# An attention and feed-forward kernel: the barrier ahead of the attention loop is replaced by single waits, and weight work moves into the first steps

## The chip, the cores and the metric

One core of a Trainium2 chip runs one program, written by hand with explicit semaphores. The metric is the device time of one execution in microseconds (us). A difference is called one when it is over 2% of the time before.

## The reference, cut to what matters

The input x has 2 batches of 1024 tokens by 256 features. After a layer norm without gain, xn goes two ways, and out = x + attention(xn) + ffn(xn).

```python
kv_c = xn @ W_kv_down                 # 64 wide latent per token
q_c  = xn @ W_q_down                  # 192 wide
k    = [kv_c @ W_k_nope, rope(kv_c @ W_k_rope)]      # 4 key heads, 128 + 64 wide
q    = [q_c @ W_q_nope, rope(q_c @ W_q_rope)]        # 16 heads
attn = softmax(causal(q @ k.T / sqrt(192)))          # float32, 1024 x 1024 per head
o    = (attn @ (kv_c @ W_v)) @ W_o
ffn  = quant_linear(gelu(quant_linear(xn, w1, b1)), w2, b2)   # 8 bit integers, per-tensor
                                                              # and per-row scales
```

## The kernel before, in words

Each engine (PE is TensorE, ACT ScalarE, DVE VectorE, POOL GpSimd, SP SyncE) runs its own list of instructions strictly in the written order; `wait_ge` holds an engine until a semaphore reaches a value. Float32 products are kept accurate by splitting each operand into a high and a low part (three matmuls for one).

**The prologue** normalises x, transposes it (`turn_xn`), projects it to queries and latents (`down`), splits the results (ACT makes `_hi`, DVE makes `_lo`), makes the rotated keys of the first two chunks, and joins per key head g the query and key weights (`turn_weights`, `join_weights`; `weight_high` on ACT; `weight_low` on DVE for the joined part and on POOL for the rotary part) into `w_split[g % 2]`, which SP stores to DRAM (`store_wq`) and loads head by head into `wq[r]` (`load_wq`). Then come, in this order, the things that the change touches:

- PE: `first_queries(0)` (two chunks of 512 tokens, five matmuls each, into the one PSUM bank `misc`, line 1038 by way of the helper `mm`), 16 transposes of the scaled latents `kv_f` (line 1246), `first_queries(1)`, and 16 products of the value weights and W_o into four banks (`WVO_BANKS`).
- ACT: `both_chunks` copies the queries (line 597), scales `kv_f` (line 632), splits the first query (`query_high`, line 602), copies the latents (`kv_tok`, line 636), splits the value products (`wvo_hi`, line 641), and rounds the feed-forward weights to integers: `weight_integers` scales w1 in eight instructions and w2 in two (line 624) and casts each to bfloat16 (line 628).
- DVE: `latent_powers`, the rotation of the first query (lines 887 to 890), `kv_tok` low parts (line 894), the largest entries per row of w1 and w2 (lines 899 and 900), `wvo_lo` (line 911).
- SP loads w1 and w2 (lines 340 and 342) into the memory of `w_split`, once that is stored.
- Every engine then raises a semaphore `prep_*` and waits for those of the other four (ACT from line 644): **the barrier**. The attention buffers (`q_hi`, `p_src`, `pt`, `o_norm` and others) share memory with prologue buffers; the barrier makes that safe.

**The loop** has 32 steps, one for each (key-head group g, batch b, head r), and a 33rd that finishes. A step has six units of query rows, `UNITS = ((7,), (3,), (6,), (5, 1), (2,), (4, 0))`, row block i having (i + 1) * 128 keys. For unit u PE makes the scores (`scores`); DVE takes the largest of each row (`maxima`, line 848); ACT takes exp twice, to fp16 and to float32 (`exponentials`, lines 662 and 668); DVE subtracts for the low part (`low`, line 856); SP transposes both halves by DMA (`turn_unit`, line 356); one step later PE multiplies them with the latents (`values`), and at the last unit DVE normalises. PE may be three units ahead: `scores(n, u)` waits for the `low` three units back. POOL rotates the query of the next step and splits it (`rotate`, `query_high`, `query_low`, lines 450 to 472).

Between units PE does **extra jobs**, all through the one bank `misc`, each waiting until the one before it is read out (`misc_used`). `misc_of(n)` lists them as (unit, kind, number): `query` makes the query of step n + 2 in two chunks (units 1 and 4), `turn` and `out` the output projection, `ka`/`kb` the rotated keys of a later chunk, `w`/`x` transposes of integer weights and activations (read out by ACT, lines 614, 616 and 612), `xmax` a spread of the largest activation. `EXTRA` places the irregular ones. DVE also has `largest` (line 793, at `LARGEST_AT`) and `round_part` (line 942, at `ROUND_AT`).

After the loop comes the feed-forward part, which the change leaves alone but for the places of its buffers.

Of the kernel before, what the change touches and what calls it, by code (L numbers as in the profile page):

```python
# [20 lines left out]
P = 128  # L21
B, T, D = 2, 1024, 256
H, HKV = 16, 4
# [12 lines left out]
RES = 4  # L36
# [17 lines left out]
WVO_BANKS = (0, 1, 2, 6)  # L54
# [14 lines left out]
EXTRA = {0: [(0, "ka", 2), (2, "kb", 2), (3, "w", 0), (5, "w", 1)],  # L69
# [7 lines left out]
LARGEST_AT = {(0, 3): 0, (0, 5): 1, (1, 1): 2, (1, 3): 3}  # L77
ROUND_AT = {(2, 1): 0, (2, 3): 1, (2, 4): 2, (2, 5): 3}
# [4 lines left out]
def misc_of(n):  # L83

    r, usual = n % REP, []
    if n + 2 < LAST:
        usual += [(1, "query", 0), (4, "query", 1)]
# [21 lines left out]
def build(nc, x, w_kv_down, w_k_nope, w_k_rope, w_v, w_q_down, w_q_nope, w_q_rope, w_o, w1, b1, w2, b2,  # L109
          cos_rows, sin_rows, out):  # L110
    with ExitStack() as ctx:
# [52 lines left out]
        with ExitStack() as upper_rows_of_keys:  # L164
# [12 lines left out]
        wd = sb("wd", [P, 2, QR + LAT], F32, prep)  # L177
        wd_hi = sb("wd_hi", [P, 2, QR + LAT], F32R, prep)
# [35 lines left out]
        att.close()
# [7 lines left out]
        hid = sb("hid", [P, 2, INNER // P, T], F32, ffn)  # L222
        s2_row = sb("s2_row", [P, 2, D], F32, ffn)
        b2_row = sb("b2_row", [P, 2, D], F32, ffn)
        dg = sb("dg", [P, 2, P], F32, ffn)
        hq = sb("hq", [P, INNER // P, CH], BF16, ffn)
        hq2 = sb("hq2", [P, INNER // P, CH], BF16, ffn)
        res = [sb(f"res{i}", [P, 2, D], F32, ffn) for i in range(RES)]
# [8 lines left out]
            prep_pe prep_act prep_dve prep_pool prep_sp  # L237
            score_done max_done hi_done exp_done lo_done pv_done head_read misc_full misc_used
            rotated pool_step qhi_done qlo_done o_hi_done norm_step
# [30 lines left out]
        def _(sp):  # L270
# [58 lines left out]
            for r in range(2):  # L329
                load_wq(r, r)  # L330
            store_wq(1)
            first_keys(0)
            store_wq(2)
            store_wq(3)
            sp.wait_ge(S["down_psum"], 2 * NPART)
            sp.wait_ge(S["wkr_split"], 3)
            sp.wait_ge(S["wqk_psum"], HKV)
            sp.wait_ge(wq_stored[0], 16 * 2)

            sp.dma_start(w1_sb, w1.rearrange("(p t) n -> p t n", p=P)).then_inc(S["w12_in"], 16)  # L340
            sp.wait_ge(wq_stored[1], 16 * 2)
            sp.dma_start(w2_sb, w2.rearrange("(t p) n -> p t n", p=P)).then_inc(S["w12_in"], 16)

            for r in range(2, REP):
                load_wq(r, r)

            sp.sem_inc(S["prep_sp"], 1)
# [1046 lines left out]
```

## Time and profile before

| what | us |
|---|---|
| median of 2 runs (763.39 and 765.48) | 764.44 |
| the profiled execution, own time | 767.12 |
| its span, first to last instruction | 765.3 |
| busy in the span: PE, DVE, ACT, POOL | 637.6, 537.0, 473.0, 450.0 |

The difference between an execution's time and its span lies around the program. Times in rows are counted from the span's start. "PEclk" is the granted clock of TensorE as a share of 2.4 GHz; it has two levels, 1 and 0.5, so that a mean between them says for which share of a stretch it was low. "DMA share" is the mean busy share of the 16 DMA engines. A row of busy time by stage gives the stretch, its length, the busy time of PE, PEld (weight loads of TensorE), DVE, ACT and POOL, each with its count of instructions, then PEclk, DMA share and GB/s.

### The profile page before, as it was taken

The page shows a single profiled execution, that of the slowest core. Times are in us where ns is not written, and L with a number is a line of the kernel's source. Part 1 is how long each engine was busy: PE and PEld are TensorE (multiplying, and loading weights), DVE is VectorE, ACT ScalarE, POOL GpSimd, SP SyncE. Part 2 cuts the span into 40 slices and gives each one's busy share as a digit, 9 for nine tenths or more (in the row PEclk, how much of TensorE's full clock was granted, in tenths as well). Part 3 has the DMA queues.
Part 4 walks back from the last instruction along what each step waited for, and adds up shares of the span by engine and source line. Part 5 has one row for each costly group of instructions (what it writes and reads, how often), then busy time and mean ns, then how long its engine had stood idle before and what let it go on. Part 6 is the DMA issues. An engine that isn't in the chain of part 4 may idle for free.

```text
span 765.3 us, 15787 instructions
## 1 busy us (share of the span) xinstructions
PE 637.6 (83%) x6282; PEld 500.0 (65%) x6282; DVE 537.0 (70%) x826; ACT 473.0 (62%) x728; POOL 450.0 (59%) x239
## 2 busy tenths in 40 slices
PE   8897578767897989898989798979888989896856
PEld 6664356556686767766767686668666767675535
DVE  6748468854576867686777676767776867686796
ACT  3554766555556756665657666756676767565664
POOL 2321573944666487738776766666676768550225
PEclk9785899999999999999999999999999999997989
DMA  9855266776899888868978788878878788677103
GB/s 255 271 193 192 35 111 138 144 147 116 190 157 145 147 158 147 145 121 170 160 147 149 145 129 149 157 142 147 135 142 135 148 135 141 109 141 132 29 0 111
DMA packets 326682, 108.35 MB, mean 142 GB/s; under 512 B 308881, under 2 KB 317649, under 8 KB 326481
## 3 DMA queue, kind: packets, MB, share of 16 engines
q1 hardware_dynamic: 325824, 106.75, 71.2%
q8 instruction: 50, 0.82, 0.5%
q10 hardware_dynamic: 784, 0.59, 0.3%
q14 instruction: 24, 0.19, 0.1%
HBM read 21.30 MB, written 10.49 MB: 42 GB/s over the span
## 4 chain that ended last, share of the span: by engine, by line
PE 45%; DVE 24%; ACT 15%; issue 8%; POOL 5%; DMA 2%; SPq 0%; POOLq 0%; ACTq 0%; DVEq 0%
PE psum L1038 43%; DVE small L848 10%; ACT psum L668 7%; ACT p_src L662 3%; DVE p_src L856 3%; DVE o_lo L874 3%; ACT o_hi L652 2%; DVE hid L1018 1%; DMA pt<-p_src 1%; DVE small L987 1%; DVE o_norm L868 1%; DMA acc<-in_L_attn_x 1%; POOL res L504 1%; DVE acc L743 1%; ACT w_split L624 1%
## 5 line engine op out<-in xcount | busy, mean ns | idle before, releaser
L662 ACT ACTIVATE p_src<-psum,small 128x1024 f16<-128x1024 f32 (+7 forms) x256 | 183.4, 742 | 213.2 <-DVE small L848 213.2
L848 DVE TENSOR_REDUCE small<-psum 128x1 f32<-128x1024 f32 (+7 forms) x256 | 186.9, 751 | 94.0 <-PE psum L1038 94.0
L856 DVE TENSOR_TENSOR p_src<-psum,p_src 128x1024 f16<-128x1024 f32 (+2 forms) x192 | 182.4, 950 | 33.0 <-ACT psum L668 33.0
L1038 PE MATMUL psum<-k_hi,q_hi 128*128 128x512 f32 (+2 forms) x384 | 164.0, 427 | 30.3 <-DVE p_src L856 15.8
L668 ACT ACTIVATE psum<-psum,small 128x1024 f32<-128x1024 f32 (+7 forms) x256 | 178.1, 719 | 0.0
L450 POOL TENSOR_TENSOR q_swap<-q_raw,sin_sb 32x1024 f32<-32x1024 f32 x31 | 74.0, 2387 | 146.7 <-ACT q_raw L597 132.0
L1038 PEld LDWEIGHTS psum<-kv_tok,pt 128*128 128x128 f16 x3456 | 120.4, 100 | 40.0 <-issue 27.8
L1038 PE MATMUL psum<-kv_tok,pt 128*128 128x65 f16 (+1 forms) x3456 | 139.2, 197 | 7.8 <-DMA pt<-p_src 4.3
L1038 PE MATMUL psum<-k_hi,q_lo 128*128 128x512 f32 (+2 forms) x384 | 136.3, 355 | 0.0
L1038 PE MATMUL psum<-k_lo,q_hi 128*128 128x512 f32 (+2 forms) x384 | 136.2, 355 | 0.0
L1038 PEld LDWEIGHTS psum<-k_hi,q_hi 128*128 128x128 f32 x384 | 78.6, 205 | 40.0 <-issue 10.4
L1038 PE MATMUL psum<-qc_hi,wq 128*128 128x512 f32 x128 | 59.3, 464 | 34.9 <-DVE o_lo L874 22.2
L465 POOL TENSOR_TENSOR q_lo<-q_raw,q_hi 128x1024 fp32r<-128x1024 f32 x32 | 76.7, 2397 | 16.4 <-ACT q_hi L602 13.9
L1038 PEld LDWEIGHTS psum<-k_hi,q_lo 128*128 128x128 f32 x384 | 75.7, 197 | 7.8
L1038 PEld LDWEIGHTS psum<-k_lo,q_hi 128*128 128x128 f32 x384 | 76.9, 200 | 2.2
L456 POOL TENSOR_TENSOR q_raw<-q_raw,cos_sb 64x1024 f32<-64x1024 f32 x31 | 74.2, 2393 | 2.4
L459 POOL TENSOR_TENSOR q_raw<-q_raw,q_swap 64x1024 f32<-64x1024 f32 x31 | 73.6, 2374 | 2.4
L453 POOL TENSOR_TENSOR q_swap<-q_raw,sin_sb 32x1024 f32<-32x1024 f32 x31 | 73.3, 2365 | 2.4
L874 DVE TENSOR_TENSOR o_lo<-psum,o_hi 128x512 fp32r<-128x512 f32 x32 | 22.1, 691 | 55.3 <-ACT o_hi L652 55.3
L1038 PE MATMUL psum<-cmask,ident 128*128 128x128 bf16 x256 | 59.9, 234 | 0.0
L1038 PEld LDWEIGHTS psum<-qc_hi,wq 128*128 128x128 f32 x128 | 25.1, 196 | 43.0 <-issue 25.1
L1038 PEld LDWEIGHTS psum<-cmask,ident 128*128 128x128 bf16 x256 | 25.3, 99 | 39.2 <-issue 34.9
(160 smaller groups left out, 927.5 us busy)
## 6 DMA issues: line engine op xcount, KB each, us to landing
pt<-p_src SPq DMA_TRANSPOSE x384, 3.2
wq_split<-w_split SPq DMA_DIRECT2D x4, 1024.0 KB, 5.4
k_rotated<-k_split SPq DMA_DIRECT2D x8, 512.0 KB, 3.5
wq<-wq_split SPq DMA_DIRECT2D x16, 256.0 KB, 4.0
acc<-in_L_attn_x SPq DMA_DIRECT2D x4, 512.0 KB, 7.6
ffn_t<-in_L_attn_W_o SPq DMA_DIRECT2D x1, 2048.0 KB, 20.5
k_hi<-k_rotated SPq DMA_DIRECT2D x8, 256.0 KB, 3.7
k_lo<-k_rotated SPq DMA_DIRECT2D x8, 256.0 KB, 4.6
```

The source lines that it names most:

```text
L450: pool.tensor_tensor(q_swap[0:HR, :], raw[HR:ROPE, :], sin_sb[HR:ROPE, :], ALU.mult)\
L453: pool.tensor_tensor(q_swap[HR:ROPE, :], raw[0:HR, :], sin_sb[0:HR, :], ALU.mult)\
L456: pool.tensor_tensor(raw[0:ROPE, :], raw[0:ROPE, :], cos_sb[0:ROPE, :], ALU.mult)\
L459: pool.tensor_tensor(raw[0:ROPE, :], raw[0:ROPE, :], q_swap[:, :], ALU.add).then_inc(S["pool_step"], 1)
L465: pool.tensor_tensor(q_lo[s % 2][:, :], q_raw[s % 2][:, :], q_hi[n % 2][:, :], ALU.subtract)\
L652: act.activation(o_hi[pair][:, k * CH:(k + 1) * CH], misc[:, :], ACT.Copy).then_inc(S["o_hi_done"], 1)
L662: ins = act.activation(p_src[u][:, 0, at:at + w], psum[:, COLS[i]:COLS[i] + w], ACT.Exp, bias=nb)
L668: ins = act.activation(ps, ps, ACT.Exp, bias=nb)
L848: dve.tensor_reduce(sm["mcol"][:, NT * (n % 2) + i:NT * (n % 2) + i + 1], psum[:, COLS[i]:COLS[i] + (i + 1) * P], AX.X, ALU.max, negate=True)\
L856: dve.tensor_tensor(p_src[u][:, 1, :], psum[:, o:o + WIDE[u]], p_src[u][:, 0, :], ALU.subtract)\
L874: dve.tensor_tensor(o_lo[pair][:, c], misc[:, :], o_hi[pair][:, c], ALU.subtract).then_inc(S["misc_used"], 1)
L1038: ins = pe.matmul(dst, lhs, rhs, start=start, stop=stop, skip_group_check=True)
```

## The change

1. The `prep_*` barrier is gone. Buffers are laid so that what the loop writes first lies over what is dead first, and single waits guard the rest. w1 and w2 get memory of their own beside the loop's buffers.
2. The first two queries are made from `w_split[0]` directly, not from the loaded `wq`: `first_queries(0)` before `turn_xn(2)`, `first_queries(1)` after `down(3)`. Their copies on ACT move to the same places. POOL, not DVE, rotates the first query and splits it, ahead of `weight_low(2)` and `weight_low(3)`. `latent_powers` stands on DVE between `weight_low(2)` and `weight_low(3)`.
3. Value products move to units 0 to 3 of step 0 (PE `join_outputs`, ACT `wvo_high`, DVE `wvo_low` one unit later), over banks 5 and 6; the first eight latent transposes to unit 4 of step 0, the other eight become an extra job `kv` of step 1.
4. SP issues the loads of w1 and w2 after units 2 and 3 of step 0. The row maxima of w1 and w2 move to DVE at units 0 and 2 of step 1; the scaling on ACT behind the exponentials of units 3 and 4 of step 1; the two casts behind unit 5 of step 1 and unit 0 of step 2.
5. Extra jobs move later: those of steps 0, 1, 3 and 4 are spread over steps 0 to 4 as below, with `largest` from steps 0 and 1 to step 2 and `round_part` from step 2 to step 3. The queries of step 1 stand at units 2 and 5.

```diff
-WVO_BANKS = (0, 1, 2, 6)
+WVO_BANKS = (5, 6, 5, 6)
-EXTRA = {0: [(0, "ka", 2), (2, "kb", 2), (3, "w", 0), (5, "w", 1)],
-         1: [(0, "w", 2), (2, "w", 3), (3, "ka", 3), (5, "kb", 3), (5, "xmax", 0)],
-         3: [(3, "x", 0), (5, "x", 1), (5, "x", 2)],
-         4: [(0, "x", 3), (0, "x", 4), (2, "x", 5), (3, "x", 6), (5, "x", 7)],
+EXTRA = {0: [(0, "ka", 2), (2, "kb", 2)],
+         1: [(0, "kv", 1)],
+         2: [(0, "ka", 3), (2, "kb", 3), (3, "w", 0), (5, "w", 1), (5, "xmax", 0)],
+         3: [(3, "w", 2), (5, "w", 3), (5, "x", 0)],
+         4: [(0, "x", 1), (0, "x", 2), (2, "x", 3), (3, "x", 4), (3, "x", 5), (5, "x", 6), (5, "x", 7)],
-LARGEST_AT = {(0, 3): 0, (0, 5): 1, (1, 1): 2, (1, 3): 3}
-ROUND_AT = {(2, 1): 0, (2, 3): 1, (2, 4): 2, (2, 5): 3}
+LARGEST_AT = {(2, 1): 0, (2, 2): 1, (2, 3): 2, (2, 4): 3}
+ROUND_AT = {(3, 0): 0, (3, 2): 1, (3, 4): 2, (3, 5): 3}
 # SP, in turn_unit and the loop
+                elif u == 5:
+                    sp.wait_ge(S["kvt_psum"], 1)
+                        if n == 0 and u in (2, 3):
+                            sp.wait_ge(wq_stored[u - 2], 16 * 2)
+                            (load w1 after unit 2, w2 after unit 3)
 # POOL
+            pool.wait_ge(S["tab_in"], 32)
+            pool.wait_ge(S["wqr_lo"], 2 * 2)
+            rotate(0, 2)
+            pool.wait_ge(S["down_psum"], 2 * NPART)
+            split_query(0)
+            for g in range(2, HKV):
+                weight_low(g)
 # ACT, prologue and loop
             keys_high(1)
+            both_chunks(0)
             xt(2)
...
             down(3)
+            both_chunks(1)
             weight_high(2)
+                if n == 0 and u == 0:
+                    act.wait_ge(S["wqr_lo"], 2 * HKV)
+                    if n == 0 and j < 4:
+                        wvo_high(j)
+                    if n == 0 and j == 4:
+                        act.wait_ge(S["kvt_psum"], 1)
+                        latents_high(0, bank[5])
+                    if (n, j) == (1, 3):
+                        weight_rounded(0, w1_sb, INNER // P)
+                    if (n, j) == (1, 4):
+                        weight_rounded(1, w2_sb, D // P)
+                    if (n, j) == (1, 5):
+                        weight_integers(0, w1_sb, w1q, "w1q_done")
+                    if (n, j) == (2, 0):
+                        weight_integers(1, w2_sb, w2q, "w2q_done")
 # DVE, loop
+                    if n == 0 and 0 < j < 5:
+                        wvo_low(j - 1)
+                    if n == 0 and j == 5:
+                        latents_low(0, bank[5]).then_inc(S["kvt_lo"], 1)
+                    if (n, j) in ((1, 0), (1, 2)):
+                        weight_largest(j // 2)          # waits for both loads
+                    if (n, j) == (1, 1):
+                        latents_low(1, misc[:, :]).then_inc(S["misc_used"], 1)
+                    if (n, j) == (3, 0):
+                        dve.wait_ge(S["w2q_done"], 1)
 # PE, prologue and loop
+            first_queries(0)
             turn_xn(2)
...
             down(3)
+            first_queries(1)
             join_weights(2)
             turn_weights(3)
             join_weights(3)
+                    if n == 0 and j < 4:
+                        join_outputs(j)
+                    if n == 0 and j == 4:
+                        pe.wait_ge(S["wvo_lo_done"], 3)
+                        pe.wait_ge(S["kv_pow"], 1)
+                        turn_latents(bank[5], 0).then_inc(S["kvt_psum"], 1)
+                    if n == 1 and j == 0:
+                        pe.wait_ge(S["ones_set"], 3)
+                        pe.wait_ge(S["wvo_lo_done"], 4)
+                        pe.wait_ge(S["kvt_lo"], 1)
```

## Rows read from the trace of the kernel before

**Rows 1.** Busy time by stage, last stage ahead of the loop
```profile
54.50:83.60 29.10, 16.62 (x69) 10.42 (x68) 17.99 (x24) 17.25 (x27) 2.36 (x1) 0.62 0.36 133
```
**Rows 2.** The chain that ended last, 75 to 80 us (start, us, what)
```profile
76.36 3.19 ACT w_split L624 x8
```
**Rows 3.** Timeline of PE and of DVE, the loop's first instructions
```profile
83.67 0.79 PE L1038 MATMUL psum<-k_hi,q_hi 128*128 128x512 f32 x1 [8.04 <-ACTq L646]
...
86.98 1.23 DVE L848 TENSOR_REDUCE small<-psum 128x1 f32<-128x1024 f32 x1 [9.83 <-PE psum L1038]
```
**Rows 4.** Timeline of PE in the prologue: transposes, weights joined, a query's second chunk
```profile
35.27 3.68 PE L1061 MATMUL psum<-identf,acc 128*128 128x128 f32 x16
...
46.23 2.46 PE L1038 MATMUL psum<-wkv_t,wqn_t 128*128 128x64 f32 x16
...
57.72 0.79 PE L1038 MATMUL psum<-qc_hi,wq 128*128 128x512 f32 x1 [0.69 <-ACT q_raw L597]
```
**Rows 5.** Timeline of ACT and of DVE in the prologue
```profile
47.54 0.58 ACT L535 ACTIVATE kv_f<-psum 64x512 f32<-64x512 f32 x1
...
50.31 0.86 DVE L782 TENSOR_TENSOR w_split<-psum,w_split 64x256 fp32r<-64x256 f32 x2
```
**Rows 6.** Timeline of POOL: first and last instruction of one rotation and split (of six)
```profile
102.62 2.36 POOL L450 TENSOR_TENSOR q_swap<-q_raw,sin_sb 32x1024 f32<-32x1024 f32 x1 [3.87 <-ACT q_raw L597]
...
113.59 2.38 POOL L465 TENSOR_TENSOR q_lo<-q_raw,q_hi 128x1024 fp32r<-128x1024 f32 x1
```
**Rows 7.** Busy time by stage: steps 0 to 4, then step 16
```profile
87.00:106.80 19.80, 15.29 (x97) 10.96 (x97) 14.45 (x18) 12.55 (x19) 15.37 (x8) 0.91 0.54 95
106.80:128.70 21.90, 17.12 (x176) 12.79 (x173) 16.98 (x29) 15.50 (x24) 9.54 (x6) 0.98 0.71 140
128.70:149.00 20.30, 18.07 (x204) 14.80 (x202) 18.13 (x23) 11.65 (x18) 19.50 (x10) 0.86 0.76 144
149.00:176.10 27.10, 17.32 (x147) 13.37 (x146) 13.24 (x22) 14.26 (x23) 15.70 (x8) 0.87 0.60 123
176.10:198.90 22.80, 18.12 (x194) 14.45 (x191) 11.96 (x18) 13.20 (x21) 9.26 (x5) 0.93 0.74 127
...
411.70:426.60 14.90, 13.85 (x171) 10.89 (x168) 11.96 (x20) 11.53 (x19) 13.02 (x7) 1.00 0.82 148
```
**Rows 8.** Groups by line, 67 to 86 us (xcount, busy us, mean ns, idle before)
```profile
L628 ACT ACTIVATE ffn_t<-w_split 128x2048 bf16<-128x2048 f32 x2 | 3.8, 1910 | 0.1
L624 ACT ACTIVATE w_split<-w_split,small 128x256 f32<-128x256 f32 x8 | 3.3, 496 | 0.0
L911 DVE SCALAR_TENSOR_TENSOR wvo_lo<-psum,small,wvo_hi 128x512 fp32r<-128x512 f32 x4 | 3.0, 751 | 0.5 <-DVE small L905 0.2
...
L899 DVE TENSOR_REDUCE small<-w_split 128x8 f32<-128x2048 f32 x1 | 2.3, 2277 | 0.0
...
L624 ACT ACTIVATE w_split<-w_split,small 128x1024 f32<-128x1024 f32 x2 | 2.2, 1132 | 0.0
```
**Rows 9.** Timeline of DVE and PE: unit 3 and end of step 3, step 16's unit 3
```profile
161.69 1.28 DVE L848 TENSOR_REDUCE small<-psum 128x1 f32<-128x768 f32 x2
...
172.50 1.11 PE L1268 MATMUL psum<-identf,acc 128*128 128x128 f32 x4 [3.20 <-ACT ffn_t L612]
...
176.09 1.23 DVE L848 TENSOR_REDUCE small<-psum 128x1 f32<-128x1024 f32 x1 [4.60 <-PE psum L1038]
...
419.18 1.29 DVE L848 TENSOR_REDUCE small<-psum 128x1 f32<-128x768 f32 x2 [0.80 <-PE psum L1038]
```
**Rows 10.** Instructions of lines 793 and 942 (ns min/median/max, first and last start)
```profile
L793 DVE TENSOR_REDUCE small<-acc x4: 1202/1208/1209, 97.3 to 119.9; 128x1 f32<-128x1024 f32 x4
...
L942 DVE TENSOR_SCALAR acc<-acc,small x4: 1152/1325/2787, 133.5 to 146.3; 128x1024 f32<-128x1024 f32 x4
```
**Rows 11.** DMA issues in the prologue and in step 5 (KB each, us to landing)
```profile
w_split<-in_L_ffn_w SPq DMA_DIRECT2D x2, 1024.0 KB, 6.0
...
acc<-in_L_attn_x SPq DMA_DIRECT2D x1, 2048.0 KB, 8.7
```

More of the change, by code:

```diff
@@ L86, in misc_of @@
     if n + 2 < LAST:
-        usual += [(1, "query", 0), (4, "query", 1)]
+        usual += [(2, "query", 0), (5, "query", 1)] if n == 1 else [(1, "query", 0), (4, "query", 1)]
     if n < LAST:
@@ L328, in _ @@
             sp.wait_ge(S["wt_psum"], 1)
-            for r in range(2):
+            sp.wait_ge(S["wd_split"], 2)
+            sp.wait_ge(S["wkr_split"], 3)
+            for r in range(2, REP):
                 load_wq(r, r)
@@ L332, in _ @@
             first_keys(0)
+            for r in range(2):
+                load_wq(r, r)
             store_wq(2)
             store_wq(3)
[L335 to L347, printed above, removed]
             def turn_unit(n, u):
@@ L440, in _, with rotate @@
                 keys_low(n)
-            for g in range(1, HKV):
-                weight_low(g)
-            pool.wait_ge(S["wqr_lo"], 2 * HKV)
+            weight_low(1)
             HR = ROPE // 2
-            def rotate(n, s, used):
-                raw = q_raw[s % 2]
+            def rotate(n, used):
+                raw = q_raw[n % 2]
                 pool.wait_ge(S["misc_used"], used)
@@ L907, in _, with latents_low, weight_largest @@
-            dve.sem_inc(S["w_scaled"], 1)
-            for k in range(4):
+            weight_low(3)
+            def latents_low(k, src):
+                dve.wait_ge(S["kvt_hi"], k + 1)
+                return dve.tensor_tensor(kv_tok[:, 8 * k:8 * k + 8, VC:VC + LAT], src.rearrange("p (t l) -> p t l", l=LAT),
+                                         kv_tok[:, 8 * k:8 * k + 8, 0:LAT], ALU.subtract)
+            def weight_largest(k):
+                dve.wait_ge(S["w12_in"], 32)
+                name = "w1s" if k == 0 else "w2s"
+                chained(dve.tensor_reduce(sm[name], w1_sb if k == 0 else w2_sb, AX.X, ALU.max, apply_absolute_value=True))
+                chained(dve.tensor_scalar(sm[name], sm[name], 1.0 / QMAX, Q_EPS, ALU.mult, ALU.max))
+                chained(dve.reciprocal(sm["r" + name], sm[name]))
+                if k:
+                    dve.sem_inc(S["w_scaled"], 1)
@@ L1169, in first_queries @@
             def first_queries(m):
-                pe.wait_ge(wq_in[m], 16)
                 for k in range(2):
-                    query(0, m, k, 2 * m + k)
+                    query(0, m, k, 2 * m + k, w_split[0][:, m, :, :])
+            pe.wait_ge(S["wqr_lo"], 2)
+            pe.wait_ge(S["wqk_lo"], 3)
+            first_queries(0)
+            turn_xn(2)
+            turn_xn(3)
+            turn_weights(2)
+            down(2)
+            down(3)
+            first_queries(1)
+            join_weights(2)
+            turn_weights(3)
+            join_weights(3)
+            pe.wait_ge(S["wqt_copied"], 2 * HKV)
             def scores(n, u):
```

216 lines of the change are left out of this document (87 added, 129 removed).

## The prediction

> **What bounds the kernel now.** I read the chain that ended last first, then the timeline of each engine from 30 us to the loop's start, then busy time by stage. The reader is to see three things.
>
> First, the barrier costs more than any engine's work. In the last stage ahead of the loop, 29.1 us, PE is busy 16.6, DVE 18.0, ACT 17.3, POOL 2.4, at a mean granted clock of 0.62, so TensorE stood at the lower of its two levels for most of it [rows 1]. The chain ends there in ACT's rounding of the feed-forward weights [rows 2], which nothing needs before the extra jobs `w` of step 0, and PE idles 8.04 us for ACT's line 646, the barrier [rows 3]. The loop's first row maximum starts at 86.98.
>
> Second, a plain step (step 16: two queries, nothing else) takes 14.9 us with PE busy 13.85 at full clock, so in the steady loop PE is the bound. Steps 0 to 4 take 19.8, 21.9, 20.3, 27.1 and 22.8, together 111.9, with no engine full in any [rows 7]: there the extra jobs' waits bound.
>
> Third, those waits have one shape. An extra job is read out by ACT behind the unit's exponentials; a second job of the same unit stops PE until then (3.20 us), and DVE then waits 4.60 for the next step's scores [rows 9].
>
> **The start of the loop.** I follow the new order from 35.3, where PE in both kernels has joined weights 1 and, before, goes on to `turn_xn(2)` [rows 4].
> - `first_queries(0)` is inserted. A chunk at the low clock runs from 57.72 to about 60.2, 2.5 us; 0.69 is lost to ACT's copy between chunks [rows 4]. The second chunk I take at 1.6, as the clock rose here before: 35.3 + 2.5 + 0.7 + 1.6 = 40.1.
> - From `turn_xn(2)` to the end of `down(3)` PE took 35.27 to 46.23, 11.0; the 16 transposes in it took 3.68 and I take 2.3 with the denser stream: 49.8.
> - ACT's copies end 1.9 after `down(3)` (48.12 against 46.23) [rows 4, 5]; behind them the first chunk's copy, 0.6, then the second chunk, 1.3: 53.6. POOL's rotation is beside this: from 41, one rotation and split takes 13.35 (102.62 to 115.97) [rows 6], so the query is split at 54.4; `weight_low(2)` and `(3)` follow ACT and are early.
> - Weights 2 are joined, 2.46: 56.1. ACT's and DVE's splits are 2.4 more (48.87 to 51.17 before, end at [rows 5]), with `turn_weights(3)` behind them: 58.6. Weights 3 are joined, 2.5 to 4 by the clock: 61.8.
> - Scores of unit 0 to their first maximum took 3.3 at the low clock (83.67 to 86.98) [rows 3], 1.7 at full; DVE's own `weight_low(3)` ends no earlier than 64.2. The first maximum comes at 64.6 where it came at 86.98: **-22.4**. All at full clock gives 62.8, all at the low one 67.5.
>
> ACT's scaling of the latents (2 us) ends with that maximum and is hidden by it; if DVE were 1 us earlier it would show.
>
> **Steps 0 to 4.** Nothing of the removed work vanishes; it returns here.
> - Step 0 loses two `w` jobs and two `largest` (1.2 each [rows 10]) and gains 3.0 on DVE for the value products [rows 8], I take as much on ACT (the same four tiles), and 0.6 each for latents. Each unit's cycle (low part, scores three units on, maximum, exponentials) grows by 0.7, but the stall of a `w` before the second query goes. 19.0 (17 to 21).
> - Step 1, units 0 to 2. A plain step takes 7.5 there (411.7 to 419.18 [rows 9]), of which DVE, busy 11.96 of 14.9 [rows 7], works 6.0. Added are two row maxima, 2.28 each [rows 8] and 0.5 of small operations, and 0.65 of latents: 12.2. Ahead of the first, DVE waits for both loads, and behind it stand the maxima of units 1 to 5, so ACT and PE too. SP issues w2 behind the transposes of unit 3, about 16.4 into step 0; a load of 1 MB landed in 6.0 with few DMAs beside, 2 MB in the loop in 8.7 [rows 11]. So it lands at 22.4 to 25.1; DVE stands there at 21. I take a wait of 2.5, near the row of the same load: 14.7.
> - From there to unit 3 of step 2, ACT is the bound. It owes 11.5 of its own [rows 7] and 3.3 + 2.2 + 3.8 of weights [rows 8], 20.8 without a gap, after 1.2 for unit 3's maximum; behind it DVE has the key sum and a `largest`, 1.4: 23.4, against 14.9 in a plain step.
> - The rest of step 2 has a job before the second query and two jobs in unit 5 (`w` 1, `xmax`). Step 3 before had that shape and took 14.4 (161.69 to 176.09), against 7.4 plain [rows 7, 9]; part of it was at the low clock. 13.0.
> - Step 3 keeps its pattern (`w`, `w`, `x` for three `x`) and gets the rounding, four of 1.3 [rows 10]. DVE idles 13.9 of 27.1 there [rows 7], and two of the four stand where DVE would wait for scores; 27.3 (26 to 31).
> - Step 4 has seven `x` for five. A second job in unit 5 costs the 3.2 of [rows 9]; the one in unit 3 shares the stall that is there. 26.0 (25 to 29).
>
> Sum: 19.0 + 14.7 + 23.4 + 13.0 + 27.3 + 26.0 = 123.4 against 111.9: **+11.5**. Nothing from step 5 on changes. Net -10.9: of the profiled execution's 767.12 (span 765.3 and 1.8 around it) 756.2 stay. The median of the runs is 2.7 lower, 764.44; the difference carries over: **753.5**.
>
> For the rounding in step 3, the row of 2.79 among three of 1.15 to 1.42 [rows 10] is one that ran while POOL worked. The Trainium skill (SBUF — State Buffer, Who interferes with whom) says why: a `tensor_scalar` in a two-port mode and a GpSimd instruction exclude each other for the whole of an instruction. By it all four could wait out a POOL instruction, 2.8 each, and step 3 would be 31; three of four rows did not, so I stay at 27.3.
>
> **Rivals.**
> - *The added work hides.* In steps 1 and 2 DVE is busy 35.1 and ACT 27.2 of 42.2 [rows 7]; if the new work fell into the gaps, as steps that are not full allow, only step 4 would grow: -22.4 - 1 + 4 = -19.4, **745**. For it: no engine is over 90% there. Against: the order in each queue is fixed, and ACT's weight work stands in one block of 20.8 with PE only three units ahead. Chance 0.20.
> - *The wait for w2 is long.* If the load shares the DMA engines evenly with the transposes (busy 0.54 of step 0 [rows 7]), 6.0 becomes 13, DVE waits 8.4 and not 2.5, and the gain is 5.0: **759**. From 13.4 us of waiting on, the whole gain is gone. Against: 2 MB landed in 8.7 in the loop [rows 11]. Chance 0.10. The Trainium skill (DMA: Bandwidth & Descriptors, Issuing engines are not separate DMA queues) has that rule: all DMAs end on the same 16 engines and interleave.
> - *Slower: the clock.* Steps 0 to 4 feed PE thinly. At the low clock a plain step's 13.85 us of PE becomes 27.7. Were steps 0 to 4 granted only 1.2 GHz, they would take five times some 29, 145 and not 123.4, and the time would be **775**; it decides from 10.9 us more, about half of them low. For it: 0.62 ahead of the loop [rows 1]. Against: 0.86 to 0.98 in steps 0 to 4 [rows 7]. Chance 0.06.
> - *The start is held elsewhere,* by POOL. The split query is due at about 61.8 and comes at 54.4; POOL would have to be late by 7 before it counts, by 18 to undo the gain: **764**. Chance 0.05.
>
> **Numbers.** The forecast has 0.59, with a range of its own of 749 to 758. The range of 744 to 762 takes in the first two rivals and leaves out the clock, the held start and the tails, under 0.2. Two per cent, about what a measurement of this kernel can tell from no change, lie at 749.2 and 779.7. Faster by more: the first rival and a tenth of the forecast, 0.25. Slower by more: the clock case at its worst, 0.04. Within: 0.71.
>
> **What would show it.** Right: line 848 first starts at 64 to 66; DVE waits 1 to 4 us for the w2 load in step 1; ACT has no gap from unit 3 of step 1 to unit 2 of step 2; steps 0 to 4 take about 19, 24, 27, 27 and 26, and the rest what it took. Wrong: a first maximum after 68 (then look at POOL's rotation and at the granted clock from 50 to 65), or steps 1 and 2 together under 46 (the work hid) or over 55.

## The result, and the profile after

| what | before | after |
|---|---|---|
| median, us | 766.38 (30 runs) | 772.47 (31 runs) |
| profiled execution, own time (span) | 767.12 (765.3) | 774.18 (772.4) |
| first row maximum of the loop | 86.98 | 66.65 |
| steps 0 to 4 together | 111.9 | 141.5 |
| from the end of step 4 to the end of the span | 566.4 | 564.3 |

The ratio is 1.0079, with an interval of 1.0057 to 1.0101: the changed kernel is 0.8% slower, where 753.5 had been forecast. That is within the 2% that was taken as "no change", on the other side of it, and outside the range. (The two runs shown before the prediction had a median of 764.44; 30 runs have 766.38.)

The loop starts 20.3 us earlier, its first five steps take 29.6 longer, and the rest is 2.1 shorter: -20.3 + 29.6 - 2.1 = +7.2, against 774.18 - 767.12 = 7.06. So the start came nearly as forecast, and steps 1 to 4 took back more than it gave. Steps 1 and 2 together take 63.0, over the 55 that the prediction had named as a sign of being wrong. The same stages as [rows 7], after (stretch, its length, PE, PEld, DVE, ACT and POOL busy with their counts, PEclk, DMA share, GB/s):

```profile
66.60:85.50 18.90, 17.15 (x101) 10.88 (x100) 15.30 (x21) 13.88 (x23) 11.40 (x6) 1.00 0.76 173
85.50:114.00 28.50, 17.27 (x183) 13.35 (x184) 19.23 (x26) 15.39 (x27) 10.64 (x6) 0.82 0.82 164
114.00:148.60 34.60, 23.78 (x187) 17.88 (x184) 20.14 (x32) 20.58 (x29) 23.64 (x11) 0.70 0.41 78
148.60:178.00 29.40, 19.58 (x191) 15.43 (x188) 16.84 (x24) 15.10 (x23) 12.46 (x7) 0.84 0.65 126
178.00:208.10 30.10, 21.72 (x195) 17.24 (x194) 12.13 (x19) 15.64 (x25) 11.33 (x7) 0.84 0.55 106
```

Two things are to be seen. No engine is full in any of the steps from 1 on: ACT is busy 20.6 of 34.6 in step 2, PE 23.8. And the granted clock, 0.86 to 0.98 in steps 1 to 4 before, is 0.70 to 0.84. With two levels, 1 and 0.5, the share of a stretch at the low one is twice what PEclk lacks to 1: in steps 1 to 4 that is 10.3 + 20.8 + 9.4 + 9.6 = 50 us, where [rows 7] give 0.9 + 5.7 + 7.0 + 3.2 = 17.

What lengthens step 1 is on SP's queue and then on DVE. First SP's timeline of the changed kernel, with its line 354 (the transposes of a unit) between the two loads of weights:

```profile
80.54 0.58 SPq L364 DMA_DIRECT2D w_sb<-in_L_ffn_w  x1
81.16 5.44 SPq L354 DMA_TRANSPOSE pt<-p_src  x2
86.65 0.58 SPq L366 DMA_DIRECT2D w_sb<-in_L_ffn_w  x1
```

The same line over 68 to 94 us (min, median and max of its 13 issues, ns):

```profile
L354 SPq DMA_TRANSPOSE pt<-p_src x13: 1190/1253/4144, 69.1 to 92.7; - x13
```

The second transpose behind the 1 MB load of w1, at 82.46, took 4.14 us to issue and not 1.25, so the load of w2 left at 86.65, 20.0 into step 0. DVE's timeline of the changed kernel shows who waited:

```profile
66.65 1.23 DVE L855 TENSOR_REDUCE small<-psum 128x1 f32<-128x1024 f32 x1 [0.81 <-PE psum L1045]
...
85.54 1.22 DVE L855 TENSOR_REDUCE small<-psum 128x1 f32<-128x1024 f32 x1
92.54 2.29 DVE L904 TENSOR_REDUCE small<-w_sb 128x8 f32<-128x2048 f32 x1 [4.91 <-DMA w_sb<-in_L_ffn_w]
94.86 1.68 DVE L905 TENSOR_SCALAR small<-small 128x8 f32<-128x8 f32 x1
96.58 0.20 DVE L906 RECIPROCAL small<-small 128x8 f32<-128x8 f32 x1
96.82 0.69 DVE L855 TENSOR_REDUCE small<-psum 128x1 f32<-128x512 f32 x1
```

DVE idles 4.91 us in front of line 904, and the row maximum of unit 1, which stands behind the weights' maxima in its queue, starts at 96.82, 10.06 after that of unit 0 has ended. The chain that ended last goes through steps 1 and 2 like this (start, us, what):

```profile
86.65 5.87 DMA w_sb<-in_L_ffn_w
...
92.54 2.30 DVE small L904
...
99.39 5.17 PE psum L1045 x16
104.56 0.02 issue
104.58 1.30 DVE small L855 x2
...
108.60 2.91 ACT w_sb L601 x7
...
112.42 2.11 ACT w_sb L601 x2
...
116.37 1.82 ACT ffn_t L608
118.19 0.50 ACT q_raw L578
118.69 0.04 issue
118.73 7.67 PE psum L1045 x40
...
131.27 1.21 DVE small L855 x2
...
134.90 0.95 ACT ffn_t L591
135.85 0.04 issue
135.89 5.24 PE psum L1045 x16
...
148.55 1.24 DVE small L855
```

Lines 601 and 608 are ACT's weight work. Behind it stands ACT's copy of a query (`q_raw`, line 578), the read-out of the one bank `misc`, and PE stops for that read. PE's timeline shows this stop at 118.73, and two more at 135.89 and 145.17, where PE waits for ACT to read a weight job out (`ffn_t`, line 591):

```profile
99.39 0.77 PE L1045 MATMUL psum<-qc_hi,wq 128*128 128x512 f32 x1 [7.82 <-DVE kv_tok L897]
...
113.61 1.69 PE L1045 MATMUL psum<-kv_tok,pt 128*128 128x65 f16 x36 [2.14 <-DVE o_norm L875]
118.73 0.79 PE L1045 MATMUL psum<-k_hi,wkr_hi 64*128 64x512 f32 x1 [3.43 <-ACT q_raw L578]
135.89 0.79 PE L1045 MATMUL psum<-qc_hi,wq 128*128 128x512 f32 x1 [4.07 <-ACT ffn_t L591]
145.17 0.48 PE L1155 MATMUL psum<-identf,small 128*128 128x128 f32 x1 [3.33 <-ACT ffn_t L591]
```

A 512 column matmul takes 0.79 at 118.73 and 135.89, where the same size took 0.47 to 0.50 at full clock. So a stop is paid for twice: while PE stands, and by what follows at half the rate. At 118.73 the low clock is older than the stop: PEclk is 0.62 from 114 to 115 and 0.50 from 115 to 118.7, and PE, which had idled 2.14 before 113.61, stopped at 115.3.

ACT's weight block is what the first of the three stops waits for, and not the other two. ACT's timeline of step 2, units 2 and 3, shows ACT waiting for row maxima by then:

```profile
127.56 1.01 ACT L657 ACTIVATE p_src<-psum,small 128x896 f16<-128x896 f32 x1 [1.86 <-DVE small L855]
132.50 1.26 ACT L657 ACTIVATE p_src<-psum,small 128x768 f16<-128x768 f32 x2 [1.63 <-DVE small L855]
```

### The profile page after: what moved, and what is told of

Same layout as the page of the kernel before. It is cut to its first block, busy times and chain, and to the rows that moved or that the text cites. A ratio compares the mean times of both kernels' runs of the same rounds, so it can differ in the third digit from the quotient of the medians.

```text
span 772.4 us, 15780 instructions
## 1 busy us (share of the span) xinstructions
PE 642.7 (83%) x6282; PEld 503.5 (65%) x6282; DVE 531.7 (69%) x822; ACT 471.1 (61%) x727; POOL 459.4 (59%) x244
## 4 chain that ended last, share of the span: by engine, by line
PE 46%; DVE 23%; ACT 15%; issue 8%; POOL 4%; DMA 3%; SPq 0%; POOLq 0%; ACTq 0%; DVEq 0%
PE psum L1045 44%; DVE small L855 10%; ACT psum L663 6%; ACT p_src L657 3%; DVE p_src L863 3%; DVE o_lo L881 3%; DMA pt<-p_src 2%; ACT o_hi L645 2%; DVE hid L1025 1%; DVE small L994 1%; POOL res L505 1%; DMA w_sb<-in_L_ffn_w 1%; DVE acc L754 1%; ACT w_sb L601 1%; ACT q_raw L578 1%
## 5 line engine op out<-in xcount | busy, mean ns | idle before, releaser
L1045 PE MATMUL psum<-k_hi,q_hi 128*128 128x512 f32 (+2 forms) x384 | 164.1, 427 | 21.2 <-DVE p_src L863 16.6
L452 POOL TENSOR_TENSOR q_swap<-q_raw,sin_sb 32x1024 f32<-32x1024 f32 x32 | 76.0, 2375 | 175.6 <-ACT q_raw L578 175.2
L1045 PEld LDWEIGHTS psum<-k_hi,q_hi 128*128 128x128 f32 x384 | 78.5, 204 | 31.1 <-DVE p_src L863 11.4
L1045 PE MATMUL psum<-qc_hi,wq 128*128 128x512 f32 x120 | 56.6, 471 | 35.1 <-DVE o_lo L881 18.4
L458 POOL TENSOR_TENSOR q_raw<-q_raw,cos_sb 64x1024 f32<-64x1024 f32 x32 | 76.2, 2382 | 2.5
L461 POOL TENSOR_TENSOR q_raw<-q_raw,q_swap 64x1024 f32<-64x1024 f32 x32 | 76.0, 2376 | 2.5
L455 POOL TENSOR_TENSOR q_swap<-q_raw,sin_sb 32x1024 f32<-32x1024 f32 x32 | 75.6, 2363 | 2.5
L881 DVE TENSOR_TENSOR o_lo<-psum,o_hi 128x512 fp32r<-128x512 f32 x32 | 22.1, 691 | 55.3 <-ACT o_hi L645 55.3
L1045 PEld LDWEIGHTS psum<-qc_hi,wq 128*128 128x128 f32 x120 | 24.4, 203 | 41.4 <-issue 27.8
```

What stands on the lines that cost most here:

```text
L452: pool.tensor_tensor(q_swap[0:HR, :], raw[HR:ROPE, :], sin_sb[HR:ROPE, :], ALU.mult)\
L455: pool.tensor_tensor(q_swap[HR:ROPE, :], raw[0:HR, :], sin_sb[0:HR, :], ALU.mult)\
L458: pool.tensor_tensor(raw[0:ROPE, :], raw[0:ROPE, :], cos_sb[0:ROPE, :], ALU.mult)\
L461: pool.tensor_tensor(raw[0:ROPE, :], raw[0:ROPE, :], q_swap[:, :], ALU.add).then_inc(S["pool_step"], 1)
L881: dve.tensor_tensor(o_lo[pair][:, c], misc[:, :], o_hi[pair][:, c], ALU.subtract).then_inc(S["misc_used"], 1)
L1045: ins = pe.matmul(dst, lhs, rhs, start=start, stop=stop, skip_group_check=True)
```

## The experiments

Each was timed beside the kernel before. "Steps" are the times from one step's first row maximum to the next's, for steps 0 to 4. Between sets of runs the ratios are compared, not the medians.

| kernel | steps 0 to 4, us | median | ratio to before (interval) |
|---|---|---|---|
| the changed kernel | 18.9 28.5 34.5 29.5 30.0 | 772.47 | 1.0079 (1.0057 to 1.0101) |
| e1_early_loads | 18.9 22.0 34.6 30.2 27.8 | 767.30 | 0.9997 (0.9962 to 1.0032) |
| e2_fill | 21.0 33.3 32.6 26.9 26.2 | 772.97 | 1.0097 (1.0062 to 1.0131) |
| e3_early_fill | 18.9 25.8 30.9 26.9 26.2 | 760.80 | 0.9943 (0.9912 to 0.9975) |
| e4_no_act_weights | 21.1 25.4 29.8 29.5 30.0 | 764.02 | 0.9983 (0.9944 to 1.0022) |
| e5_early_fill24 | 20.1 21.5 32.6 26.9 26.2 | 756.53 | 0.9867 (0.9811 to 0.9922) |
| e6_fill24 | 20.1 28.8 32.6 26.9 26.2 | 763.59 | 0.9968 (0.9939 to 0.9996) |
| e7_before_fill | (kernel before, with filler) | 763.36 | 0.9952 (0.9914 to 0.9989) |
| e8_spread | 23.0 20.5 31.4 26.9 26.3 | 759.59 | 0.9894 (0.9839 to 0.9949) |
| e9_largest | 20.0 22.1 29.8 26.9 26.3 | 758.45 | 0.9881 (0.9837 to 0.9926) |
| e10_noact | 20.2 19.5 28.4 26.9 26.3 | 754.11 | 0.9827 (0.9780 to 0.9873) |
| e11_keys | 21.2 23.1 25.1 26.4 26.2 | 753.50 | 0.9816 (0.9770 to 0.9863) |
| e12_both | 20.0 22.8 24.8 26.5 26.3 | 754.18 | 0.9827 (0.9784 to 0.9870) |
| e13_keys_nofill | 20.9 23.0 25.6 28.1 29.1 | 761.13 | 0.9905 (0.9868 to 0.9943) |
| e14_keys_alone | 20.9 27.5 26.0 31.1 29.9 | 767.59 | 0.9994 (0.9962 to 1.0026) |

### The wait for the load

e1 issues w1 ahead of the loop and w2 after unit 0 of step 0. The loads' memory still lies over `w_split`, so each waits for the stores from there.

```diff
             store_wq(2)
             store_wq(3)
+            sp.wait_ge(wq_stored[0], 16 * 2)
+            (load w1)
...
-                        if n == 0 and u in (2, 3):
-                            sp.wait_ge(wq_stored[u - 2], 16 * 2)
-                            (load w1 after unit 2, w2 after unit 3)
+                        if n == 0 and u == 0:
+                            sp.wait_ge(wq_stored[1], 16 * 2)
+                            (load w2)
```

> Only the two weight loads move: w1 is issued right before the loop, w2 after the transposes of unit 0 of step 0. Theory A (the DVE wait for w2 in step 1, 4.9 us, opens a PE gap of 7.8 us, the granted clock falls and the following steps run their PE parts at 1.2 GHz): the wait is gone, step 1 is 7 to 10 us shorter, step 2 some us shorter at a higher granted clock; the time is 8 to 13 us under that of the changed kernel. Theory B (the doubled extra jobs and ACT's weight blocks cost the same whatever the clock): 5 us less at most, all of it in step 1, steps 2 to 4 as they were.

Steps 1 and 2 of e1, by stage:

```profile
85.60:107.60 22.00, 16.71 (x179) 12.85 (x180) 18.20 (x26) 15.38 (x27) 10.67 (x6) 0.92 0.74 142
107.60:142.20 34.60, 23.68 (x187) 17.82 (x185) 20.36 (x32) 20.60 (x29) 23.63 (x11) 0.70 0.41 78
```

DVE no longer waits for a load. Step 1 falls by 6.5; step 2 doesn't move at all, not in its length and not in its clock. The wait cost 0.8% (1.0079 - 0.9997, some 6.3 us), between the 5 of theory B and the 8 of theory A, and it is not what ails step 2.

### The clock

e2 puts matmuls on constants ahead of ten of PE's waits in steps 1 to 4, into a bank that PE owns there, so that TensorE has work where it stood. They compute nothing that is used.

```diff
+FILL = {(1, "query", 0): 56, (2, "ka", 3): 24, (2, "query", 1): 28, (2, "xmax", 0): 24, (3, "query", 0): 10,
+        (3, "query", 1): 24, (3, "x", 0): 26, (4, "x", 2): 12, (4, "x", 5): 22, (4, "x", 7): 24}
+                        if (n, kind, k) in FILL:
+                            pe.wait_ge(S["lo_done"], NS * n + j - 1)
+                            o = psum[:, COLS[UNITS[(j + 1) % NS][0]] // CH * CH:][:, 0:2 * P]
+                            keep_clock(o, FILL[n, kind, k])
```

> The changed kernel with matmuls on constants put in front of ten waits of PE in steps 1 to 4, as long as those waits were, so that TensorE does not idle there. Theory A: the granted clock in steps 1 to 4 goes from 0.70-0.84 to over 0.95, the half-clock parts of the chain (some 20 of 123 us) halve, and the time falls by 8 to 12 us though the 4.9 us wait stays. Theory B: the clock rises, but the time stays within 3 us of the changed kernel, since ACT and DVE set the pace.

The filler of step 1 did harm. In PE's timeline of e2 it could start only after the wait for DVE, and then held PE for 8.95 us:

```profile
100.16 8.95 PE L1046 MATMUL psum<-ones_b 128*128 128x256 bf16 x56 [6.04 <-DVE p_src L864]
```

Steps 2 to 4 were 1.9, 2.6 and 3.8 shorter, and the ratio was no better than that of the changed kernel. e3 has the early loads and this filler; e5 the same without the entry of step 1; e6 the filler of steps 2 to 4 without the early loads; e7 is the kernel before with filler at five of its own waits, in steps 0, 3 and 4.

> Both edits. Theory A: 13 to 18 us under the changed kernel, so 755 to 760. Theory B: 5 us under, 767. Where the filler in step 1 now stands ahead of a short wait (6 us of filler for the query there), it costs up to 5 us of its own.

> The changed kernel with both weight loads issued early and with filler matmuls on constants ahead of nine waits of PE in steps 2, 3 and 4, none in step 1. Theory (two separate losses, the wait for the load in step 1 and the low granted clock in steps 2 to 4, and the filler of step 1 cost time of its own): steps 0 to 4 take 19, 22, 31, 27 and 26, together 125, the granted clock is at least 0.95 in steps 2 to 4, and the median is 756 to 758, ratio to before near 0.988. Rival (the filler of step 1 is what kept the clock of step 2 up): step 2 stays at 34 to 35 and the median is 761 to 763.

> The changed kernel with its loads where they are and the same filler in steps 2 to 4 alone. Theory (the two losses add): step 1 stays at 28.5, steps 2 to 4 take 31, 27 and 26, and the median is 763 to 765, 7 to 9 us under the changed kernel. Rival (late work of the weights and not the clock sets steps 2 to 4): they stay at 34, 29 and 30 and the median at 771 to 773, whatever the clock shows.

> The kernel before with filler matmuls ahead of five waits of PE: one of step 0, three of step 3, one of step 4. Theory (the low clock is a loss that the change brought, not one that every version has as much of): its steps 0 to 4 have 17 to 20 us at the low clock and not 50, so the filler wins at most 3 us: ratio 0.996 to 1.000. Rival (the filler helps any version as much): ratio 0.988 to 0.992, and then the clock is no cause of the difference between the two kernels.

Steps 2 to 4 of e5:

```profile
107.70:140.40 32.70, 27.32 (x285) 21.43 (x282) 23.00 (x32) 20.38 (x29) 21.65 (x11) 0.95 0.42 82
140.40:167.30 26.90, 22.40 (x233) 18.25 (x230) 18.27 (x25) 15.10 (x23) 12.53 (x6) 1.00 0.76 138
167.30:193.50 26.20, 23.61 (x254) 19.38 (x250) 12.05 (x19) 15.56 (x25) 12.71 (x7) 1.00 0.57 121
```

At a granted clock of 1.00, steps 3 and 4 take 26.9 and 26.2, where 27.3 and 26.0 had been forecast; at 0.84 they took 29.4 and 30.1 with the same jobs. The filler of steps 2 to 4 is worth 1.0079 - 0.9968 = 1.1%, 8.5 us. e3, with the filler of step 1, is 10.4 us under the changed kernel by its ratio and not the 13 to 18 of theory A; its step 1 takes 25.8, against 21.5 in e5. Filler at waits of its own helps the kernel before too, by 0.5%, 3.7 us (my expectation for e7 said at most 3; its rival at least 6). So by these two about 4.8 us of the filler's gain are the change's own loss, with an interval of some 4 us on either side, and the rest was there before. The two kernels have filler at different waits, so that this is an estimate and no measurement. The Trainium skill (TensorE: Matmul & The Clock Gate, HAM oscillation — how this bites in real kernels) says that a wait of TensorE for its data can drop the clock, so that the work behind the wait starts slow. The matmuls of 0.77 and 0.79 above, behind 7.82 and 4.07 of idling, agree.

In e5 step 2 is still some 5.6 over the forecast 27, at a clock of 0.95. Some of that is the filler itself: one of its stretches came late, ran 4.90 where 28 such matmuls need 3.2 at full clock, and stood in the way. The rest had to be something else.

### ACT's weight work, and DVE

e4 leaves out ACT's scaling and casts of the weights (the weight jobs turn the identity in their place), and e10 leaves out the same from e5. e8 is e5 with the weights' maxima in step 0, unit 5 and step 1, unit 0, and ACT's scaling in four pieces behind units 1 to 4 of step 1. e9 is e5 with the four `largest` back at their places of before.

```diff
 # e4, e10
-                    ins = act.activation(w[:, t, :], ...)
-                act.activation(q, w, ACT.Copy, bias=-MAGIC)
 # e8
-                    if (n, j) in ((1, 0), (1, 2)):
-                        weight_largest(j // 2)
+                    if (n, j) in ((0, 5), (1, 0)):
+                        weight_largest(n)
 # e9
-LARGEST_AT = {(2, 1): 0, (2, 2): 1, (2, 3): 2, (2, 4): 3}
+LARGEST_AT = {(0, 3): 0, (0, 5): 1, (1, 1): 2, (1, 3): 3}
```

> The changed kernel without ACT's scaling and casts of w1 and w2 (11.4 us with its neighbours in steps 1 and 2); the w jobs transpose the identity instead. The loads, the row maxima and DVE's wait stay. Theory A: 3 to 6 us less, as the wait and most PE gaps stay. Theory B (ACT's blocks bound steps 1 and 2): 9 to 11 us less, step 2 at 24 or under.

> As the kernel with early loads and filler in steps 2 to 4, with ACT's scaling and casts of the two weights left out and the four weight jobs turning the identity instead. Theory (at full clock the ACT work is a small part of what is left over the forecast): step 1 loses 1 to 2 us, step 2 falls from 32.6 to 30 or 31, median 2 to 4 us less. Rival (ACT's weight work is still what sets step 2): step 2 falls to 27 or less, median 6 us less or more.

> As the first kernel of this set (early loads, filler in steps 2 to 4), and the weight work moved ahead: row maxima of w1 in unit 5 of step 0 and of w2 in unit 0 of step 1, the scaling on ACT in four pieces behind units 1 to 4 of step 1; the casts stay. Theory (the block of ACT's weight work still costs step 2 some 4 us at full clock): step 1 takes 21 to 23, step 2 26 to 28, and the median is 752 to 755. Rival (step 2 is long for its doubled jobs, three of them read out behind one another, and not for the block): step 2 stays at 30 to 31 and the median is within 1.5 us of the first kernel's.

> As the kernel with early loads and filler in steps 2 to 4, with the four row maxima of the attention's sum back where the kernel before had them (units 3 and 5 of step 0, 1 and 3 of step 1) in place of units 1 to 4 of step 2. Theory (DVE is what is late in step 2: a maximum of 1.2 us stands in its queue ahead of the next row maximum four times): step 2 falls from 32.6 to 29 or 30, steps 0 and 1 grow by 0 to 2.4, median 1 to 3 us less than without the move. Rival (DVE has room in step 2 and the jobs through the one bank set its length): step 2 stays within 1 us of 32.6 and steps 0 and 1 grow, so the median is the same or up to 2 us more.

In the changed kernel itself (e4) leaving ACT's weight work out takes 3.1 off step 1 and 4.7 off step 2, and 1.0079 - 0.9983 = 0.96%, 7.4 us, off the whole, between theory A's 6 and theory B's 9. PE's timeline of e4 shows which stop of step 2 that was:

```profile
117.90 0.50 PE L1042 MATMUL psum<-k_hi,wkr_hi 64*128 64x512 f32 x1 [0.22 <-ACT q_raw L578]
133.99 0.79 PE L1042 MATMUL psum<-qc_hi,wq 128*128 128x512 f32 x1 [5.54 <-ACT ffn_t L591]
143.26 0.48 PE L1152 MATMUL psum<-identf,small 128*128 128x128 f32 x1 [3.25 <-ACT ffn_t L591]
```

The first stop is gone, 0.22 for 3.43, and the other two stay, 5.54 and 3.25, and so does part of the low clock: PEclk of step 2 is 0.83. They come of the weight job in unit 3, which ACT reads behind that unit's exponentials, and of the pair in unit 5.

With early loads and filler, at a clock of 1.00 against 0.95, leaving ACT's work out took 2.0 off step 1 and 4.2 off step 2 (e10 against e5), of which step 2's share lies between what my theory and its rival had said; the ratio fell by 0.4%, with intervals that overlap. Taking the work ahead (e8) brought nothing: step 1 got 1.0 shorter, step 2 1.2, step 0 2.9 longer. So another place for ACT's block was no cure. Moving DVE's `largest` out (e9) took 2.8 off step 2, in an execution whose step 2 was at full clock, and added 0.6 to step 1; the time did not follow (0.9881 against 0.9867). None of the four made step 2 come under 28.

### The jobs of step 2

e11 is e5 with the two key jobs of chunk 3 in step 1, where the kernel before had them though in other units, and the weight jobs one to a unit; step 2's filler is cut to 38 of 76 matmuls. e12 is e11 with e9's move. e13 is e11 without filler. e14 is the changed kernel with the jobs moved and nothing else.

```diff
-         1: [(0, "kv", 1)],
-         2: [(0, "ka", 3), (2, "kb", 3), (3, "w", 0), (5, "w", 1), (5, "xmax", 0)],
+         1: [(0, "kv", 1), (3, "ka", 3), (4, "kb", 3)],
+         2: [(2, "w", 0), (3, "w", 1), (5, "xmax", 0)],
```

> As the kernel with early loads and filler in steps 2 to 4, with the two key jobs of chunk 3 in units 3 and 4 of step 1 and the two weight jobs of step 2 in its units 2 and 3, so that no unit of step 2 has two jobs and its filler is a third. Theory (the jobs of step 2 through one bank, each waiting for the read of the one before, set its length at full clock): step 2 falls from 32.6 to 25 to 27, step 1 grows by 1 to 3, median 3 to 5 us less. Rival (the jobs cost the same wherever they stand): steps 1 and 2 keep their sum of 54 within 1.5 us.

> The row maxima and the key jobs moved together, as in the two kernels that move one each. Theory (both are late in step 2 for reasons of their own): the median is 4 to 7 us under that of the kernel with early loads and filler in steps 2 to 4, at 749 to 753. Rival (one hides behind the other, or the work crowds step 1): no better than the better of the two.

> Early loads and the key jobs in step 1 with the weight jobs of step 2 one to a unit, and no filler at all. Theory A (the low clock of step 2 is made by the stops that the doubled jobs cause, so placing them apart is enough): step 2 takes 25 to 27 with less than 8 us at the low clock, and the median is within 3 us of the same kernel with filler, 754 to 757, since only steps 3 and 4 lose 2 to 3 each. Theory B (the clock falls in steps 1 to 4 in any case without filler): step 2 takes 29 to 32, half of it or more at the low clock, and the median is 759 to 763.

> The changed kernel with only the key and weight jobs of steps 1 and 2 placed as in the kernel beside it; loads where they are, no filler. Theory A (the three losses are separate): step 1 keeps the wait for the load, 28 to 31, step 2 falls from 34.5 to 25 to 27, median 764 to 767. Theory B (the wait for the load in step 1 brings the clock down, and step 2 inherits it): step 2 stays at 30 or more with over 12 us at the low clock, median 769 to 773.

Steps 1 to 4 of e11:

```profile
88.30:111.40 23.10, 18.24 (x184) 14.07 (x185) 21.39 (x30) 15.79 (x28) 9.37 (x5) 0.93 0.71 126
111.40:136.50 25.10, 21.98 (x258) 18.29 (x254) 18.14 (x27) 19.76 (x29) 18.92 (x10) 0.93 0.63 122
136.50:162.90 26.40, 21.62 (x216) 17.46 (x215) 17.28 (x24) 15.12 (x23) 15.25 (x7) 1.00 0.72 127
162.90:189.20 26.30, 23.70 (x256) 19.46 (x253) 12.10 (x19) 15.58 (x25) 12.80 (x7) 1.00 0.66 121
```

Steps 1 to 4 of e14:

```profile
85.60:113.10 27.50, 19.41 (x190) 14.60 (x191) 21.38 (x30) 15.41 (x27) 9.61 (x5) 0.88 0.79 159
113.10:139.10 26.00, 17.99 (x213) 14.45 (x210) 17.88 (x29) 20.21 (x29) 18.95 (x10) 0.93 0.55 116
139.10:170.20 31.10, 19.70 (x153) 14.99 (x153) 16.79 (x24) 15.15 (x23) 17.36 (x8) 0.80 0.58 109
170.20:200.10 29.90, 21.56 (x193) 17.00 (x191) 12.09 (x18) 15.65 (x25) 11.14 (x6) 0.84 0.56 106
```

This is most of what ailed step 2. With the jobs moved and nothing else (e14) it falls from 34.6 to 26.0, with ACT's weight work still in it (20.2 busy) and without filler, and its clock goes from 0.70 to 0.93: 3.6 us at the low level instead of 20.8. Stops of 2.99, 1.88 and 2.50 are left in it, where 3.43, 4.07 and 3.33 were, and none behind a pair in unit 5. Step 1 did not grow; step 0, which the edit does not touch, took 2.0 more in that execution, so the lengths of single steps are not sharper than that. The ratio fell by 0.85%, 6.5 us. So the jobs and ACT's weight work (e4) are worth about as much, each taken alone; no run takes both, so whether they add is not shown. Which of the moves counts most, the key jobs to step 1 or the weight jobs one to a unit, was not tried. The median was 0.6 above what theory A gave, and 1.4 below theory B's; by step 2 theory A holds. With early loads and filler (e11 against e5) steps 1 and 2 went from 54.1 to 48.2. e12 is no better than e11: the move of `largest` finds nothing left to win.

e13 divided the theories: step 2 behaved as A said (25.6, 6.7 us low), the median as B said (761.13). Steps 3 and 4 take 28.1 and 29.1 there, against 26.4 and 26.2 with filler: 1.7 and 2.9 more, about what A had allowed. But in the two profiled executions steps 0 to 4 are 4.7 longer together, and 2.6 more came behind step 4.

By their ratios the wait, the jobs and the clock add, as far as intervals of 0.3 to 0.6% on either side let one tell. From 1.0079 take 0.0082 for the wait (e1) and 0.0085 for the jobs (e14): 0.9912, measured 0.9905 (e13). Take 0.0082 for the wait and 0.0111 for the clock (e6): 0.9886, measured 0.9867 (e5). All three give 0.9801, measured 0.9816 (e11, with half of the filler in step 2). So e11, at 753.50 us, is 1.8% under the kernel before, which is not over the 2%. That this is also the figure of the forecast is chance: e11 has filler and another order of loads and jobs.

## Why the prediction was wrong

The working's terms and what came, in the profiled execution (times of the row maxima 66.65, 85.54, 104.58, 131.27 and 148.55 stand above, 178.0 and 208.1 are ends of stages):

| term | forecast | after | off |
|---|---|---|---|
| first maximum of the loop | 64.6 | 66.65 | +2.0 |
| step 0 | 19.0 | 18.9 | -0.1 |
| step 1 to its unit 3 | 14.7 | 19.0 | +4.3 |
| from there to unit 3 of step 2 | 23.4 | 26.7 | +3.3 |
| rest of step 2 | 13.0 | 17.3 | +4.3 |
| step 3 | 27.3 | 29.5 | +2.2 |
| step 4 | 26.0 | 30.1 | +4.1 |
| behind step 4 | 0 | -2.1 | -2.1 |

The sum, +18.0, is what lies between the 756.2 forecast for the profiled execution and its 774.18.

1. *The start.* Right in its mechanism, -20.3 and not -22.4, just outside the 64 to 66 that I had named; POOL did not hold it. Most of the remainder is work at the low clock: the second chunk of the first query took 2.3 and not 1.6, and weights 3 took 4.03 to join and not the 3.2 that the sum had.
2. *Step 0* was right.
3. *"I take a wait of 2.5"* in step 1 was mis-sized, 4.91, above the 4.1 that I had as the upper end. The load's own time was right (5.87 against 6.0); its issue was not, 20.0 into step 0 and not 16.4. I had counted what SP does for the transposes, and not that one of them would take 4.14 to issue behind the load of w1. In the rival "the wait for w2 is long" I had put the length on the load. The Trainium skill (DMA: Bandwidth & Descriptors, Issuing engines are not separate DMA queues) was cited there for 13 us of load; the trace has 5.87, so this is not how the wait grew. A small operation of 1.68 added 1.5.
4. *"From there to unit 3 of step 2, ACT is the bound", "the rest of step 2: 13.0".* Here the prediction failed most, 7.6 us over 36.4. ACT was the bound, as I had it, up to 118.7. But I put no cost on PE's own wait for ACT: the key job in unit 0 waits until ACT has read the query of step 1 out, behind the weight block, and PE stood 3.43 there (0.22 in e4, without that block). From 118.73 to 126.40 PE was the bound, 7.67 for 40 matmuls, the first of them at the low clock, while ACT waited 1.86 and 1.63 for row maxima where I saw it running without a gap. The rest of step 2 had the shape that I gave it, a job ahead of the second query and a pair in unit 5, with stops of 4.07 and 3.33. Its size was wrong, 17.3 and not 13.0: I took it from step 3 before, 14.4 at a PEclk of 0.88, and priced the low clock down, where it ran at 0.70. e14 shows what the order of the jobs cost: the same ACT work, the jobs apart, 26.0 for the step.
5. *Steps 3 and 4*, 6.3 over, were wrong in the clock at which they ran: at 1.00 (e5) they take 26.9 and 26.2. That these are the forecast figures is partly luck, as the rows that the forecast went by had a clock of 0.87 and 0.93.
6. *The clock rival* had 0.06, on the 0.86 to 0.98 of [rows 7]. That was the wrong evidence: it is the clock of another order of jobs. The mechanism came to 8.5 us (e6), of which about 4.8 are the change's own, where the rival had priced 145 - 123.4 = 21.6, and together with points 3 and 4 it turned the sign. I had treated these as rivals of which one comes; they added.
7. *The four roundings in step 3* by the rule on the shared port would have taken 2.8 each. Three took 0.74 and one 1.70, so staying at the lower value was right, but not for the reason given. I had read three of the four rows before as free of POOL. In the trace all four met a POOL instruction, and each ended 0.55 to 0.56 after it did. In step 3 three ran while POOL had nothing to do (152.36 to 168.92), and the fourth, 172.55 to 174.25, ended 0.56 behind a POOL instruction:

```profile
171.36 2.33 POOL L455 TENSOR_TENSOR q_swap<-q_raw,sin_sb 32x1024 f32<-32x1024 f32 x1
172.55 1.70 DVE L943 TENSOR_SCALAR acc<-acc,small 128x1024 f32<-128x1024 f32 x1
```

So they were short because POOL idled there, which the forecast took no account of. The same rule showed elsewhere. In step 1, the operation of 1.68 at 94.86 ended at 96.54, as POOL's subtraction, 94.18 to 96.52, did; in e1 one of 0.77 ended at 90.69, as a POOL instruction did at 90.67. All that agrees with what the prediction took from the Trainium skill (SBUF — State Buffer, Who interferes with whom); the operation of 1.68 cost 1.5 us.

What stays open: filler and the order of the jobs both act on the clock, and how the 8.5 us of filler divide between what the change brought and what any order of this kernel loses is known from e7 only within those intervals. Why the transpose behind the load took longer to issue was not tried. How much of the low clock in step 2 the first stop brings, and how much the other two, no run separates.

## What to carry to other kernels

Work that is moved into a loop costs what it does to the order there, not what its engines have free: list for each moved job which buffer it shares, who reads that out and what stands ahead of the reader, and give each its own unit where you can. Where moved work makes TensorE stop, price the stop twice, by its length and by what follows at the low clock, and don't take the clock from the profile of the old order. A large load ahead of short transfers on one queue can delay their issue, and with it the next load, so issue it well before it is needed and look at the issue times in the trace.

## What the runs showed of the hardware

- Behind a 1 MB load on SP's queue, the issue of one transpose took 4.14 us, against a median of 1.25. In e2, e4, e6 and e14, which issue the load at the same place, the same transpose took 3.99, 4.26, 4.17 and 4.39. Behind the load of w2, which is as large, the next four took 1.19 to 1.39 in the changed kernel; so not every load does it. In e1, with the load earlier, the longest took 2.84.
- A rounding on DVE (128x1024) that met a POOL instruction ended 0.55 to 0.56 us after that instruction, in all eight cases: four in the kernel before, one each in the changed kernel, e1, e11 and e14. With POOL idle it took 0.74. The POOL instruction that followed took 2.70 in the changed kernel (line 458, at 173.77), where the same line took 2.39 and 2.35 in step 2.
- The prologue runs at a different clock from one execution to the next with the same code. The first row maximum came at 64.70 in e14, at 66.65 in the changed kernel and at 70.86 in e3; from 35 to 50 us the granted clock was 0.89, 0.75 and 0.61. A forecast of the start to the microsecond was not to be had. The stage in e14, then in e3:

```profile
35.00:50.00 15.00, 14.31 (x66) 10.89 (x66) 5.88 (x11) 9.25 (x18) 11.42 (x7) 0.89 0.89 266
```

```profile
35.00:50.00 15.00, 14.02 (x53) 10.62 (x54) 5.17 (x10) 7.29 (x15) 9.67 (x8) 0.61 0.81 276
```
